# Attention statistics by DRAM: softmax reciprocals turned once for four slots, and row statistics taken in other slots

## The chip, the cores and the metric

The kernel runs on one core of one Trainium2 chip. The metric is the device time of one execution in microseconds (us). TensorE is PE in the rows (PEld its weight loads), VectorE is DVE, ScalarE is ACT, GpSimd is POOL, SyncE is SP; SP issues every transfer of this kernel.

## The reference

The input is x of 4 sequences x 2048 rows x 512 features, float32, with 16 heads of 32 features:

```python
h = layernorm(x)                                   # over the 512 features
q, k, v = (h @ w.T + b for w, b in ((wq, bq), (wk, bk), (wv, bv)))
s = einsum('bhqd,bhkd->bhqk', q, k) * 32 ** -0.5 + bias   # bias is -inf where |i - j| > 128
x = x + (einsum('bhqk,bhkd->bhqd', softmax(s), v) as rows) @ wo.T + bo
y = layernorm(x)
i_scale = max(abs(y)) / 127
q_in = clip(round(y / i_scale), -128, 127)
q_w = sign(wf) * (abs(wf) > 0.5 * mean(abs(wf)))   # three values
x = x + (q_in @ q_w.T) * mean(abs(wf)) * i_scale + bf
```

## The kernel before

**Tiling.** The 8192 rows are 64 blocks of 128. Four blocks are a chunk (`CB = 4`, 16 chunks `c`). The 16 heads are 4 groups of 4 heads. One block with one group is a slot, so a chunk has 16 slots `s` and the kernel has 256 slots `n = c * 16 + s`. Slot `n` takes scores of four heads (128 queries by up to 384 keys each), their softmax without the division, and the turned probabilities of slot `n - 1`. The engines run the same list of slots, each in its own program order, with semaphores between them; nothing else orders the work.

**TensorE in a slot** (`step`, L1213 and on). If `joined(n)`, that is `n % 4 == 1` and `n > 4`, it first runs `attend` for the four slots `n-5` to `n-2`: 96 products of probabilities with values into `o_bank` (L1194). Then `score(n)` (L1160), `turn(n-1)` of heads 0 and 1 (transposes, L1175), the first half of a projection unit (L1081 to L1083), `turn(n-1)` of heads 2 and 3, and the second half of the unit. `PLAN` names the unit of each slot: the slots 8, 9, 11, 12, 13, 15, 0 and 1 have a K or Q unit, 3, 4, 5, 7 a V unit, and 2, 6, 10, 14 an output unit O. A unit writes the one bank `pj` and starts only when the last unit has left it (`unit_free`): K and Q units leave by two ScalarE copies (`keep`, L671 and L673), V units by one VectorE addition (`finish`, L829), O units by `finish_out` (L854) on VectorE. All three stand at the start of the next slot on their engines.

**The division.** VectorE takes `1 / row_sum` of the four heads of slot `n-1` (`invert`, L919, 128x4). GpSimd repeats each column 32 times to a 128x128 tile `spread` (`repeat`, L585). TensorE turns that tile behind the transposes of head 3 (L1179), into the columns behind the probabilities of head 3, and VectorE copies both in one instruction (`copy_odd`, L915, 512 columns instead of 384). After `attend` of four slots VectorE multiplies `o_bank` by the four turned tiles (`normalise`, L937), ScalarE rounds the result (`att_split`, L738), GpSimd takes the rest (L577), and the O unit of the next slot but one, or the next, uses both.

**Row statistics.** For the first layer norm of chunk `c + 2`, SP loads the four blocks one after another into the one tile `x_row` (`load_row`, L383; each load waits for the `bn_stats` of the block before) in the slots 4 to 7, and VectorE takes their statistics (`block_stats`, L806 and L809) at the end of the slots 5 to 8. GpSimd takes the power -1/2 in slot 9 (`rstd`, L508 and L510), TensorE turns the 8 columns in slot 10 (L1232), ScalarE copies them (`keep_stats`, L732), and SP writes these 4 KB to DRAM (L388), waits for that, and reads them back spread over all partitions (L391): `turn_stats`. The x of chunk `c + 2`, 1 MB, is loaded at slot 8 (`load_x`, L379).

**The head.** Ahead of slot 0 the first chunk is normalised and the units X0 to X3, K0 to K3, Q0 and Q1 are run. For chunk 1 SP issues `load_row(1, i)` with other loads between them, and VectorE runs, after `head_low` of K0 and K1, four pairs of `block_stats(j, 1)` and `head_low(HEAD_KQ[2 + j])` (L884). TensorE starts slot 0 once all ten units have left.

**After slot 255** come the last O unit and the second stage: rounding, the ternary product and the final addition over 64 blocks.

## Time and profile before

| | |
|---|---|
| device time, median of 3 runs | 1622.83 us (1622.3 to 1622.85) |
| device time of the profiled execution | 1621.23 us |
| span of its trace | 1619.4 us |
| PE busy | 1575.5 us, 97% |
| DVE, ACT, POOL busy | 1157.9, 1151.8, 684.6 us |
| mean granted TensorE clock | 0.993 |

The span runs from the first to the last instruction of the trace; the device time of the same execution has some 1.8 us around it. Times inside the trace count from the start of the span.

### The profile page before, as it was taken

Reading aid. Unit: us, or ns where it says so; the run is one execution under the profiler, and the core shown is the slowest. Engines: PE = TensorE matmul, PEld = TensorE weight load, DVE = VectorE, ACT = ScalarE, POOL = GpSimd, SP = SyncE. Lnnn points to the kernel's source line nnn. Section 1 sums busy time; section 2 is a strip of 40 time slices with the busy share of each in tenths; the row PEclk is TensorE's granted clock in tenths of the full one; section 3 lists DMA queues with packets and bytes.
Section 4 is the critical chain, followed back from the end, with each engine's and each line's share of the span. In section 5 each row is a group of like instructions: output and inputs, shape, how many; then the busy total and the mean of one; then the engine's idle time right before and its main releaser. Section 6 shows DMA issues by size and latency. Waiting matters only on the chain.

```text
span 1619.4 us, 45150 instructions
## 1 busy us (share of the span) xinstructions
PE 1575.5 (97%) x16289; PEld 1234.7 (76%) x16289; DVE 1157.9 (72%) x3597; ACT 1151.8 (71%) x3084; POOL 684.6 (42%) x787
## 2 busy tenths in 40 slices
PE   8999999999999999999999999999999999998699
PEld 6777787777778787787777787787778788786454
DVE  4767767686767767776677768677676776668687
ACT  4677776767677776767677776777777676767487
POOL 5545353444535353443635354453636344323100
PEclk9999999999999999999999999999999999999799
DMA  6111211121121202112121112112120210100498
GB/s 203 54 52 34 86 35 60 41 65 55 34 73 34 86 15 80 41 44 63 34 86 34 61 41 65 51 32 79 34 87 14 80 41 27 41 28 28 150 393 316
DMA packets 59002, 116.48 MB, mean 72 GB/s; under 512 B 5160, under 2 KB 5280, under 8 KB 58784
## 3 DMA queue, kind: packets, MB, share of 16 engines
q1 hardware_dynamic: 58784, 113.59, 21.2%
q8 instruction: 134, 2.20, 0.6%
q14 instruction: 84, 0.69, 0.1%
HBM read 79.96 MB, written 33.62 MB: 70 GB/s over the span
## 4 chain that ended last, share of the span: by engine, by line
PE 91%; DVE 4%; issue 2%; ACT 1%; POOL 1%; DMA 1%; DVEq 0%; POOLq 0%; ACTq 0%
PE bank L1175 21%; PE bank L1081 15%; PE bank L1083 14%; PE bank L1082 14%; PE bank L1194 10%; PE bank L1160 10%; PE bank L1283 4%; PE bank L1179 2%; PE bank L1280 1%; PE bank L1273 1%; DVE probs_t L915 1%; DVE bn L806 1%; DVE bn_x L863 1%; DMA x_row<-in_L_attn_x_dram 1%; DVE v L829 1%
## 5 line engine op out<-in xcount | busy, mean ns | idle before, releaser
L720 ACT ACTIVATE probs<-probs,neg_max 128x384 f32<-128x384 f32 (+1 forms) x1024 | 609.9, 599 | 21.4 <-DVE neg_max L929 20.4
L929 DVE CUSTOM_DVE_ANT_0 probs<-bank,mask 128x384 f32<-128x384 f32 (+1 forms) x1024 | 509.3, 534 | 56.6 <-PE bank L1160 48.6
L1175 PE MATMUL bank<-ident,probs 128*128 128x128 f32 x2944 | 420.5, 277 | 6.7 <-ACT probs_t L713 3.5
L1175 PEld LDWEIGHTS bank<-ident,probs 128*128 128x128 f32 x2944 | 331.8, 141 | 97.2 <-issue 52.7
L713 ACT COPY probs_t<-bank 128x384 f32<-128x384 f32 (+1 forms) x512 | 237.2, 463 | 215.0 <-PE bank L1175 204.4
L915 DVE COPY probs_t<-bank 128x384 f32<-128x384 f32 (+2 forms) x512 | 312.0, 609 | 91.1 <-PE bank L1179 88.4
L585 POOL COPY spread<-inv_sum 128x128 f32<-128x128 f32 x256 | 74.8, 292 | 642.1 <-DVE inv_sum L919 469.6
L720 ACT ACTIVATION_READ_ACCUMULATOR probs<-probs,neg_max 128x1 f32 x1024 | 194.5, 190 | 0.0
L1194 PE MATMUL bank<-probs_t,v 128*32 128x128 f32 x5888 | 174.2, 274 | 0.8 <-ACT probs_t L713 0.8
L1194 PEld LDWEIGHTS bank<-probs_t,v 128*32 128x32 f32 x5888 | 156.7, 110 | 23.6 <-issue 22.5
L937 DVE TENSOR_TENSOR att<-bank,probs_t 128x512 f32<-128x512 f32 x64 | 44.3, 692 | 174.9 <-PE bank L1194 173.1
L738 ACT CAST att_hi<-att 128x512 fp32r<-128x512 f32 x64 | 39.6, 619 | 156.9 <-DVE att L937 156.9
L1081 PE MATMUL bank<-xt_hi,wk_hi 128*128 128x512 f32 x256 | 111.6, 436 | 9.7 <-DVE v L829 8.6
L1160 PEld LDWEIGHTS bank<-keys_hi,queries_hi 32*128 32x128 f32 x1152 | 53.4, 181 | 85.8 <-issue 81.3
L1160 PE MATMUL bank<-keys_hi,queries_hi 32*128 32x384 f32 (+2 forms) x1152 | 115.0, 403 | 3.7 <-DVE queries_lo L884 3.7
L1081 PE MATMUL bank<-wo_hi,att_hi 128*128 128x512 f32 x256 | 113.3, 442 | 4.4 <-POOL att_lo L577 2.9
L603 POOL TENSOR_TENSOR xt_lo<-x_in,xt_hi 128x512 fp32r<-128x512 f32 x60 | 77.5, 1292 | 86.7 <-ACT xt_hi L680 86.7
L1081 PE MATMUL bank<-xt_hi,wq_hi 128*128 128x512 f32 x256 | 112.2, 438 | 1.0 <-ACTq L675 1.0
L1081 PE MATMUL bank<-wv_hi,xt_hi 128*128 128x512 f32 x256 | 111.8, 437 | 0.3 <-ACTq L675 0.3
L1083 PE MATMUL bank<-xt_hi,wq_lo 128*128 128x512 f32 x256 | 101.9, 398 | 0.0
L1083 PE MATMUL bank<-wo_hi,att_lo 128*128 128x512 f32 x256 | 101.8, 398 | 0.0
L1083 PE MATMUL bank<-wv_hi,xt_lo 128*128 128x512 f32 x256 | 101.2, 395 | 0.0
(135 smaller groups left out, 2999.2 us busy)
## 6 DMA issues: line engine op xcount, KB each, us to landing
x_res<-in_L_attn_x_dram SPq DMA_DIRECT2D x64, 256.0 KB, 2.9
out_dram<-x_res SPq DMA_DIRECT2D x64, 256.0 KB, 2.6
out_dram<-v SPq DMA_DIRECT2D x32, 512.0 KB, 6.8
x_row<-in_L_attn_x_dram SPq DMA_DIRECT2D x60, 256.0 KB, 2.7
x_in<-in_x_turned_dram SPq DMA_DIRECT2D x15, 1024.0 KB, 5.6
ternary<-out_dram SPq DMA_DIRECT2D x15, 512.0 KB, 4.2
probs<-out_dram SPq DMA_DIRECT2D x12, 512.0 KB, 5.9
probs_t<-out_dram SPq DMA_DIRECT2D x12, 512.0 KB, 6.1
```

The lines of the kernel that those rows point to most:

```text
L585: nc.gpsimd.tensor_copy(spread[:, parity, :, :], inv_sum[:, parity, :].unsqueeze(2).to_broadcast([P, HG, DH])).then_inc(spread_done, 1)
L603: nc.gpsimd.tensor_tensor(xt_lo[:, :, cols], x_t[:, :, cols], xt_hi[:, :, cols].bitcast(F32), ALU.subtract).then_inc(x_free, 1)
L713: nc.scalar.copy(probs_t[:, n % JOIN, h * WIN + keys[0] * P:h * WIN + keys[1] * P], t_bank[0][:, keys[0] * P:keys[1] * P]).then_inc(out_ac ...
L720: nc.scalar.activation(probs[:, j, cols], probs[:, j, cols], ACT.Exp, bias=neg_max[:, j:j + 1], scale=-1.0, accum_out=row_sum[:, j:j + 1]) ...
L915: nc.vector.tensor_copy(probs_t[:, n % JOIN, h * WIN + lo:h * WIN + hi], t_bank[1][:, lo:hi]).then_inc(out_dve, 1)
L929: nc.vector.tensor_tensor_reduce(out=probs[:, j, cols], in0=scores[h][:, cols], in1=mask[:, cols], scale=-SCALE, scalar=FAR, op0=ALU.add, ...
L1081: nc.tensor.matmul(dst, stat_hi(t), mov_hi(t), start=(t == 0), stop=False)
L1082: nc.tensor.matmul(dst, stat_hi(t), mov_lo(t), start=False, stop=False)
L1083: last = nc.tensor.matmul(dst, stat_lo(t), mov_hi(t), start=False, stop=(t == KT - 1))
L1160: last = nc.tensor.matmul(scores[h][:, at:at + hi - lo], queries[part, g, rows_q], keys_part[part, g, lo:hi], start=(k == 0 and j == 0), s ...
L1175: last = nc.tensor.transpose(t_bank[h % 2][:, j * P:(j + 1) * P], probs[:, parity * HG + h, j * P:(j + 1) * P], ident[:, :])
L1194: last = nc.tensor.matmul(o_bank[h * DH:(h + 1) * DH, g * P:(g + 1) * P], v[:, k, col:col + DH], probs_t[:, n % JOIN, h * WIN + j * P:h * ...
```

## The change

Six edits. (1) GpSimd's `repeat` and TensorE's transpose of `spread` are gone from all slots; `copy_odd` of head 3 copies only probabilities. (2) `invert` writes into a tile that gathers four slots, 128x16. In each slot `4k`, k from 1 to 63, TensorE turns that tile once into 16 partitions of `o_bank`, behind `turn` of heads 0 and 1; ScalarE copies 16x128 out behind the exponential of head 0 (`keep_sums`); SP writes 8 KB to DRAM, waits, and issues four reads of 64 KB, each spreading one head's 512 numbers over its 32 partitions (`spread_sums`). `normalise` waits for these reads. (3) The last four slots keep the old way: four GpSimd copies, four transposes, one ScalarE copy. (4) Row loads go to the slots 1, 3, 5, 7 and `block_stats` to the end of the slots 2, 4, 6, 8. (5) In the head, all four rows of chunk 1 are loaded at once into four tiles, ahead of `load_x(1)`, and their statistics stand as two, `head_low` of K2, two, and the other `head_low`. (6) The SP program walks all slots, to place `spread_sums` first in slot `4k`.

```diff
-LOAD_SLOT, ROW_SLOT, STAT_SLOT = 8, 4, 10
+LOAD_SLOT, STAT_SLOT = 8, 10
+ROW_SLOTS = {1: 0, 3: 1, 5: 2, 7: 3}
...
-        PT_W = HG * WIN + P
+        PT_W = HG * WIN
...
+        def sums_turned(n):
+            return n // JOIN if n % JOIN == 0 and n > 0 else None
...
@@ sync @@
-            load_row(1, 0)
+            for i in range(CB):
+                sp.dma_start(first_rows[i], x_blocks[:, CB + i, :]).then_inc(row_loaded, 16)
             load_x(1)
-            load_row(1, 1)
             load_weight("o")
-            load_row(1, 2)
...
-            load_row(1, 3)
             turn_stats(1)
...
+            def spread_sums(k):
+                sp.wait_ge(inv_copied, k)
+                flat = out_rows[(k - 1) * P:(k - 1) * P + JOIN * HG * P // D, :].rearrange("a d -> (a d)")
+                sp.dma_start(flat.rearrange("(j p) -> j p", p=P), inv_rows[0:JOIN * HG, :]).then_inc(inv_out, 16)
+                sp.wait_ge(inv_out, 16 * k)
+                sp.wait_ge(att_done, k - 1)
+                for h in range(HG):
+                    part = flat[h * JOIN * P:(h + 1) * JOIN * P]
+                    sp.dma_start(inv_wide[h * DH:(h + 1) * DH, :], part.partition_broadcast(DH)).then_inc(inv_spread, 16)
...
-                for s, kind, i, u in us:
-                    if ROW_SLOT <= s < ROW_SLOT + CB and c + 2 < CHUNKS:
-                        load_row(c + 2, s - ROW_SLOT)
+                for s in range(SLOTS):
+                    if sums_turned(c * SLOTS + s):
+                        spread_sums(sums_turned(c * SLOTS + s))
...
+                    if s in ROW_SLOTS and c + 2 < CHUNKS:
+                        load_row(c + 2, ROW_SLOTS[s])
@@ gpsimd @@
-                    if not (first and s == 0):
-                        repeat(c * SLOTS + s - 1, (s - 1) % 2)
...
-            repeat(BLOCKS * GROUPS - 1, 1)
+            for g in range(JOIN):
+                end_repeat(g)
@@ scalar @@
+            def keep_sums(k):
+                act.wait_ge(inv_turned, k)
+                act.wait_ge(inv_out, 16 * (k - 1))
+                nc.scalar.copy(inv_rows[0:JOIN * HG, :], o_bank[0:JOIN * HG, 0:P]).then_inc(inv_copied, 1)
...
                     exponential(n, parity, 0, keys)
+                    if sums_turned(n):
+                        keep_sums(sums_turned(n))
...
+            act.wait_ge(spread_turned, 1)
+            act.wait_ge(att_done, QUADS - 1)
+            nc.scalar.copy(inv_wide[:, :], banks[0][:, :]).then_inc(spread_kept, 1)
@@ vector @@
-            for j in range(CB):
-                block_stats(j, 1)
-                head_low(HEAD_KQ[2 + j])
+            block_stats(0, 1)
+            block_stats(1, 1)
+            head_low(HEAD_KQ[2])
+            block_stats(2, 1)
+            block_stats(3, 1)
+            for u in HEAD_KQ[3:]:
+                head_low(u)
...
-                if h == HG - 1:
-                    hi = WIN + P
...
-                nc.vector.reciprocal(inv_sum[:, parity, :],
+                if n % JOIN == 0:
+                    dve.wait_ge(inv_turned, n // JOIN)
+                nc.vector.reciprocal(inv_sum[:, :, n % JOIN],
                                      row_sum[:, parity * HG:(parity + 1) * HG]).then_inc(inv_done, 1)
...
-                dve.wait_ge(out_dve, (k + 1) * JOIN * DVE_COPIES)
+                if k + 1 < QUADS:
+                    dve.wait_ge(inv_spread, 16 * HG * (k + 1))
+                else:
+                    dve.wait_ge(spread_kept, 1)
...
-                    if ROW_SLOT < s <= ROW_SLOT + CB and not no_more:
-                        block_stats(s - ROW_SLOT - 1, c + 2)
+                    if s - 1 in ROW_SLOTS and not no_more:
+                        block_stats(ROW_SLOTS[s - 1], c + 2)
@@ tensor @@
-                if h == HG - 1:
-                    pe.wait_ge(spread_done, n + 1)
-                    last = nc.tensor.transpose(t_bank[1][:, WIN:WIN + P],
-                                               spread[:, parity, :, :].rearrange("p h d -> p (h d)"), ident[:, :])
...
                     if joined(n):
                         pe.wait_ge(stat_copied, min(c + 1 + (s > STAT_SLOT), CHUNKS - 1))
+                        pe.wait_ge(inv_copied, n // JOIN)
...
                         turn(n - 1, 1 - parity, 1, keys_before)
+                    if sums_turned(n):
+                        k = sums_turned(n)
+                        pe.wait_ge(inv_done, n)
+                        pe.wait_ge(att_done, k - 1)
+                        nc.tensor.transpose(o_bank[0:JOIN * HG, 0:P], inv_sum[:, :, :].rearrange("p h g -> p (h g)"),
+                                            ident[:, :]).then_inc(inv_turned, 1)
```

## Rows read from the trace of the kernel before

**Rows 1.** The chain that ended last, whole span: shares by line.

```profile
by line: PE bank L1175 20.7%; PE bank L1081 14.8%; PE bank L1083 14.0%; PE bank L1082 13.7%; PE bank L1194 10.2%; PE bank L1160 10.2%; PE bank L1283 3.5%; PE bank L1179 1.7%; issue 1.5%; PE bank L1280 0.9%; PE bank L1273 0.9%; DVE probs_t L
```

**Rows 2.** A window, slot 11 of chunk 6: us, then busy us (instructions) of PE, PEld, DVE, ACT, POOL; PEclk.

```profile
655.42:660.49 5.07, 5.07 (x41) 3.98 (x41) 4.54 (x15) 3.41 (x11) 0.29 (x1) 1.00 0.54 177
```

**Rows 3.** The chain, slots 10 to 12 of chunk 6: start us, us, what.

```profile
651.75 0.11 PE bank L1232
651.86 0.26 PE bank L1081
...
658.99 0.11 PE bank L1179
...
662.02 0.37 PE bank L1081
```

**Rows 4.** Groups by shape: busy us, mean ns | idle before.

```profile
L915 DVE COPY probs_t<-bank 128x512 f32<-128x512 f32 x240 | 165.9, 691 | 81.0 <-PE bank L1179 78.3
L915 DVE COPY probs_t<-bank 128x384 f32<-128x384 f32 x240 | 132.7, 553 | 10.1 <-PE bank L1179 10.1
...
L1179 PE MATMUL bank<-ident,spread 128*128 128x128 f32 x256 | 69.9, 273 | 0.4 <-POOL spread L585 0.4
...
L732 ACT COPY x_row<-bank 8x128 f32<-8x128 f32 x15 | 3.8, 250 | 0.0
```

**Rows 5.** Who waited for whom, 60 to 1400 us: total, times, longest.

```profile
PEld bank L1081 <- DVE v L829: 11.9, 14, 0.9
```

**Rows 6.** The chain into the unit of slot 8, chunk 6.

```profile
637.03 0.59 DVE bn L806
...
637.93 0.58 DVE v L829
```

**Rows 7.** Timeline of ScalarE and VectorE, slots 12 and 13 of chunk 6.

```profile
662.86 0.19 ACT L720 ACTIVATION_READ_ACCUMULATOR probs<-probs,neg_max 128x1 f32 x1
...
663.91 0.48 ACT L713 COPY probs_t<-bank 128x384 f32<-128x384 f32 x1 [0.27 <-PE bank L1175]
...
668.53 0.69 DVE L937 TENSOR_TENSOR att<-bank,probs_t 128x512 f32<-128x512 f32 x1 [3.48 <-PE bank L1194]
```

**Rows 8.** SyncE: its waits (total, times, longest); four issues at the start.

```profile
SPq L391 <- DMA out_dram<-x_row: 15.2, 15, 1.5
...
0.72 1.82 SPq L397 DMA_DIRECT2D x_in<-in_L_attn_x_dram  x4
```

**Rows 9.** DMA issues: KB each, median us from issue to landing.

```profile
x_row<-in_L_attn_x_dram SPq DMA_DIRECT2D x60, 256.0 KB, 2.7
x_in<-in_x_turned_dram SPq DMA_DIRECT2D x15, 1024.0 KB, 5.6
ternary<-out_dram SPq DMA_DIRECT2D x15, 512.0 KB, 4.2
```

**Rows 10.** The head: timeline of PE, DVE, ACT; a window as in rows 2.

```profile
34.85 0.39 PE L1160 MATMUL bank<-keys_hi,queries_hi 32*128 32x256 f32 x4 [3.72 <-DVE queries_lo L884]
...
33.14 0.69 DVE L806 BATCH_NORM_STATS2 bn<-x_row 128x6 f32<-128x512 f32 x1 [2.29 <-DMA x_row<-in_L_attn_x_dram]
...
31.16 0.69 ACT L694 ACTIVATE queries_hi<-bank,bias_q 128x512 fp32r<-128x512 f32 x1
...
36.30:39.70 3.40, 3.40 (x9) 2.62 (x8) 1.08 (x7) 2.20 (x9) 3.40 (x4) 0.51 0.01 4
```

**Rows 11.** Timeline of PE, ACT and DVE, slots 8 to 13 of chunk 15.

```profile
1472.24 0.19 ACT L720 ACTIVATION_READ_ACCUMULATOR probs<-probs,neg_max 128x1 f32 x1
...
1476.29 0.69 DVE L937 TENSOR_TENSOR att<-bank,probs_t 128x512 f32<-128x512 f32 x1 [1.79 <-issue]
...
1491.65 0.19 ACT L720 ACTIVATION_READ_ACCUMULATOR probs<-probs,neg_max 128x1 f32 x1
...
1492.17 0.52 PE L1175 MATMUL bank<-ident,probs 128*128 128x128 f32 x3 [1.56 <-DVE probs_t L915]
...
1495.62 0.69 DVE L937 TENSOR_TENSOR att<-bank,probs_t 128x512 f32<-128x512 f32 x1 [1.44 <-PE bank L1194]
```

More of the change, by code:

```diff
@@ L152, in preln_block_kernel @@
         row_sum = sb("row_sum", [P, 2 * HG], F32)
-        inv_sum = sb("inv_sum", [P, 2, HG], F32)
-        spread = sb("spread", [P, 2, HG, DH], F32)
+        inv_sum = sb("inv_sum", [P, HG, JOIN], F32)
+        inv_wide = sb("inv_wide", [P, JOIN * P], F32)
+        inv_rows = sb("inv_rows", [P, P], F32)
         bn = sb("bn", [P, 2, 6], F32)
@@ L206, in preln_block_kernel @@
         inv_done = sem("inv_done")
+        inv_turned = sem("inv_turned")
+        inv_copied = sem("inv_copied")
+        inv_out = sem("inv_out")
+        inv_spread = sem("inv_spread")
         spread_done = sem("spread_done")
+        spread_turned = sem("spread_turned")
+        spread_kept = sem("spread_kept")
         turned = sem("turned")
@@ L327, in preln_block_kernel @@
         y_out = [v[:, i, :] for i in range(Y_OUT)]
-        wide = spread[:, 0, :, :].rearrange("p h d -> p (h d)")
+        wide = inv_wide[:, 0:P]
+        end_spread = x_row[:, :].rearrange("p (g h d) -> p g h d", g=JOIN, h=HG)
         int_rows = [att[:, i, :, :].rearrange("p g r -> p (g r)").bitcast(BF16)[:, j * D:(j + 1) * D]
@@ L345, in preln_block_kernel @@
         bias_f = kq
+        first_rows = [x_row[:, :], kq[:, :], x_res[:, 1, :], att[:, 1, :, :].rearrange("p g r -> p (g r)")]
         def stats_turned(c, s):
@@ L431, in step @@
                 us = units(c, first, last)
-                for s, kind, i, u in us:
-                    if ROW_SLOT <= s < ROW_SLOT + CB and c + 2 < CHUNKS:
-                        load_row(c + 2, s - ROW_SLOT)
+                for s in range(SLOTS):
+                    if sums_turned(c * SLOTS + s):
+                        spread_sums(sums_turned(c * SLOTS + s))
+                    if not any(t == s for t, _, _, _ in us):
+                        continue
+                    kind, i, u = next((kind, i, u) for t, kind, i, u in us if t == s)
+                    if s in ROW_SLOTS and c + 2 < CHUNKS:
+                        load_row(c + 2, ROW_SLOTS[s])
                     if s == STAT_SLOT and c + 2 < CHUNKS:
@@ L578, in low, with end_repeat @@
                                         ALU.subtract).then_inc(att_low, 1)
-            def repeat(n, parity):
-                pool.wait_ge(inv_done, n + 1)
-                pool.wait_ge(turned, count((n - 1) * HG))
-                hold(pool)
-                nc.gpsimd.tensor_copy(spread[:, parity, :, :], inv_sum[:, parity, :].unsqueeze(2).to_broadcast([P, HG, DH])
+            def end_repeat(g):
+                pool.wait_ge(inv_done, BLOCKS * GROUPS - JOIN + g + 1)
+                nc.gpsimd.tensor_copy(end_spread[:, g, :, :], inv_sum[:, :, g].unsqueeze(2).to_broadcast([P, HG, DH])
                                       ).then_inc(spread_done, 1)
@@ L803, in block_stats @@
                 if k > 0:
-                    dve.wait_ge(row_loaded, 16 * ((k - 1) * CB + i + 1))
+                    dve.wait_ge(row_loaded, 16 * ((k - 1) * CB + (i + 1 if k > 1 else CB)))
                     dve.wait_ge(stat_out, 16 * (k - 1))
-                nc.vector.bn_stats(bn[:, i % 2, :], x_row[:, :] if k > 0 else x_in[:, i, :]).then_inc(bn_done, 1)
+                source = x_in[:, i, :] if k == 0 else first_rows[i] if k == 1 else x_row[:, :]
+                nc.vector.bn_stats(bn[:, i % 2, :], source).then_inc(bn_done, 1)
                 dve.wait_ge(bn_done, k * CB + i + 1)
@@ L935, in normalise @@
                 dve.wait_ge(pv_done, k + 1)
-                dve.wait_ge(out_dve, (k + 1) * JOIN * DVE_COPIES)
+                if k + 1 < QUADS:
+                    dve.wait_ge(inv_spread, 16 * HG * (k + 1))
+                else:
+                    dve.wait_ge(spread_kept, 1)
                 nc.vector.tensor_tensor(att[:, b % 2, g:g + JOIN, :],
                                         o_bank[:, g * P:(g + JOIN) * P].rearrange("p (g r) -> p g r", r=P),
-                                        probs_t[:, :, HG * WIN:PT_W], ALU.mult).then_inc(att_done, 1)
+                                        inv_wide[:, :].rearrange("p (g r) -> p g r", r=P), ALU.mult).then_inc(att_done, 1)
             def step(c, half, first, last, phase):
@@ L1256, in _ @@
                 turn(last_slot, 1, h, END)
+            pe.wait_ge(spread_done, JOIN)
+            for g in range(JOIN):
+                last = nc.tensor.transpose(banks[0][:, g * P:(g + 1) * P],
+                                           end_spread[:, g, :, :].rearrange("p h d -> p (h d)"), ident[:, :])
+            last.then_inc(spread_turned, 1)
             attend(last_slot)
```

1 line of the change is left out of this document (added).

## The prediction

> **What bounds the kernel now.** On the page TensorE is busy 97% of the span. Next I read the chain that ended last, by line: nearly all of its share is TensorE's, in many small lines [rows 1]. An edit is therefore worth what it takes out of TensorE's own sequence, plus the holes in it that it closes, minus the holes it opens. One slot, by a window: 5.07 us, TensorE busy for all of it at full granted clock [rows 2]. In the chain of that slot the transpose of `spread` holds 0.11 [rows 3]. Its own duration is 273 ns [rows 4], but the next matmul starts behind it after 0.11: the price on the path is 0.11, not 0.27. Then the waits between 60 and 1400 us, for holes. One repeats: 14 times, 0.85 us each, the weight load of a unit waits for the V addition [rows 5]. The chain at such a place, slot 8, shows why: at the end of slot 7 VectorE does the statistics of an O unit and then a `block_stats`, from 637.03, so the V addition starts only at 637.93 [rows 6]. Last, the head and the last chunk, where TensorE idles for VectorE [rows 10, 11].
>
> **The transposes of `spread`.** 252 of 256 leave the slots, four stay at the end. The chain puts 1.7% of 1619.4 on the 256 [rows 1], 0.1075 each, 27.1 for 252. Eight of them are in the last eight slots, where TensorE waits for others and their 0.9 is no gain: 26.2 us off. GpSimd's copies lie beside TensorE's work and are worth nothing.
>
> **The new transposes.** 63 with 16 columns. The nearest row is the turn of the eight statistics columns, 0.11 in the chain at 651.75 [rows 3]. In slot 12, with no such turn, the first product of the unit takes 0.37, because it waits for ScalarE's two copies of the K unit before; in slot 10, behind the turn, it takes 0.26 [rows 3]. The turn lies inside that wait. The slots 0 and 12 have such a K or Q unit before them (31 of the 63): taken at nothing. The other 32 pay 0.11: 3.5 us on. Bounds 0 and 63 x 0.11 = 6.9.
>
> **The shorter copy.** `copy_odd` of head 3 goes from 691 to 553 ns [rows 4], 0.14 less on VectorE per slot, beside TensorE's unit: nothing on the path where units run. In the last eight slots it is in the chain; I take 0.14 for some six: 0.8 us off.
>
> **The moved statistics.** `block_stats` 2 goes from slot 7 to slot 6, so slot 7 keeps only the O unit's statistics, as slot 3 has them now, and the waits name no hole in slot 4. VectorE gains the 0.90 from 637.03 to 637.93 [rows 6] and another 0.14 from the copy, against a hole of 0.85. All 14 holes should close: 11.9 us off [rows 5]. Before, slots 5 and 6 carried a `block_stats` without a hole, so slots 2, 4 and 6 should as well; slot 8 has one now. On SyncE the row loads move ahead of and between the O unit's store and load; they wait only for the `block_stats` of the slot before, so none still stands in front of `spread_sums` at slot 4k. The loads of slots 1 and 8 come behind `spread_sums`, some 3 us later in their slots; 1 MB needs 5.6 [rows 9], and `load_x` is first used in slot 14. If this cover were gone, a late row would hold VectorE at the end of slot 2, up to 2.7 [rows 9] in 14 chunks; I take nothing.
>
> **The new wait.** This is the risk. In slot 4k ScalarE copies the turned sums behind the exponential of head 0, whose read starts at 662.86. The next instruction can start at 662.95 and takes 0.25 as the statistics copy does [rows 4], so the sums are out at T = 663.20. `normalise` now starts at 668.53, when the 96 products end [rows 7]. The round trip has 5.3 us. SyncE's part: the write and the wait for it. 15 such waits make 15.2 us, 1.01 each, behind an issue of 0.31 to 0.46 [rows 8]; 1.4. Three more issues before the last read leaves: four loads were issued in 1.82, 0.46 each [rows 8]; 1.4. The last read, 64 KB: no row has that size. A line through 256 KB in 2.7 and 1 MB in 5.6 gives 2.0; the spread read of 512 KB, in 4.2, is the upper end [rows 9], the write of 4 KB, 1.4, the lower. I take 2.0, since the data is an eighth of that of the 512 KB read. T + 1.4 + 1.4 + 2.0 = T + 4.8, 0.5 ahead of the need. If it is late, `maximum`, the exponentials and `att_split` stand behind `normalise` on VectorE and ScalarE. ScalarE has 0.27 idle before its second copy [rows 7], so about 0.3 of lateness is absorbed; what is beyond reaches TensorE in the slot after, through `keep`. ScalarE's own new copy, 0.25, goes into the same 0.27 of slot 4k.
>
> The row has a write to DRAM confirmed 1.0 us behind its issue [rows 8]. The Trainium skill speaks against so short a way: the page "DMA: Bandwidth & Descriptors", section "Anatomy of one DMA — SWDGE (gpsimd) path", gives a fixed cost of about 2.0 us per transfer, mostly the receipt from the target memory, heaviest for HBM. By that rule, write and last read would take 2.0 and 2.15, an estimate from the page, so the sums would arrive at T + 5.6, 0.3 late, at the edge of what is absorbed; if nothing were absorbed, 61 times 0.3 would put the time at 1604.
>
> **The last chunk.** Its slots 8 and 12 have no unit, so less lies between ScalarE's copy and `normalise`. Slot 12: the read starts at 1491.65, the copy is out at 1492.0, the sums arrive at 1496.8, `normalise` ran at 1495.62 [rows 11]: 1.2 late. Slot 8: 1472.24, out at 1472.6, there at 1477.4, against 1476.29 [rows 11]: 1.1 late. TensorE waits for others there, so I pay both and round up to 2.4 us on; bounds 0 and 4.
>
> **The head.** TensorE starts slot 0 at 34.85 behind a hole of 3.72: Q1's `head_low` stands on VectorE behind the fourth `block_stats`, which gets its row only at 33.14 [rows 10]. Now all four rows are asked for before K0 starts. 1 MB needs 5.6 [rows 9], and VectorE comes to them after the `head_low` of K1, behind 24 products. The last `head_low` then follows ScalarE's 31.16 + 0.69 [rows 10] and takes 0.75, so slot 0 starts at 32.65, 2.2 earlier. In the present trace TensorE runs behind that hole for 3.4 us at a granted clock of 0.51 [rows 10], its level of 1.2 GHz: 3.4 x 0.49, 1.6 us lost. The hole that is left is 1.5. A hole of 1.56 at 1492.17 in the last chunk [rows 11] had no slow products behind it, so I take the 1.6 as gained. 3.8 us off; bounds 0 and 4.5.
>
> **Sum.** -26.2 + 3.5 - 0.8 - 11.9 + 2.4 - 3.8 = -36.8. The profiled execution's own time is 1621.23, giving 1584.4; the median of the runs shown lies 1.6 above it: 1586.0. The four transposes and the ScalarE copy at the very end lie beside the last copies and `attend`: nothing.
>
> **Rivals.**
> - The reads are somewhat late. For: four reads in a row, and only 0.5 to spare. Against: the queues are idle then. With a landing of 3.1 they are 0.6 late, 0.3 beyond what is absorbed, 61 times: 18 us, 1604. Chance 0.12.
> - The reads are late enough to turn the sign. The last one lands like the 512 KB spread read, 4.2 [rows 9]: 1.7 late, 1.4 paid, 61 times, 85 us: 1671, slower. It decides from a landing of 3.4 on (0.6 a group eats the 36.8). Against it: the size. Chance 0.08.
> - ScalarE becomes the pace. After nine units of a chunk `keep` follows closely on the last exponential; a slot of 4.96 instead of 5.07 may not be had there. 9 x 16 x 0.11 = 16 are then not gained, and the new copy adds up to 2: 1604. For: in slot 12 TensorE already waits for it [rows 3]. Against: busy 3.41 of 5.07 [rows 2]. Chance 0.10.
> - The moved statistics do not do what they seem to: the hole of slot 8 stays, or goes to another slot. 11.9 are missing: 1598. Chance 0.07.
>
> **How the numbers follow.** The forecast has 0.63; its own range is 1580 (new transposes free, no lateness in the last chunk) to 1593 (all new transposes paid, head gains nothing). The range to 1604 takes in the fourth, the third and half of the first rival, about 0.86. What a measurement can tell from no change is 0.2%, 3 us. All cases but the second are faster; a little of that is left for sizes between: 0.89 faster, 0.02 same, 0.09 slower.
>
> **What would show it.** Slots of 4.96 us in the chain, 5.07 where the new turn stands behind a V unit; no wait of a unit for the V addition at slot 8; `normalise` still released by TensorE's 96 products and not by a transfer, outside slots 9 and 13 of the last chunk; slot 0 starting near 32.7 at full granted clock. A wait of `normalise` for the reads of `inv_wide` some 60 times in the list of waits would make the prediction wrong.

## The result

The changed kernel takes 1611.01 us in the median of six runs (1603.76 to 1615.26), the kernel before beside it 1622.46 (1620.31 to 1622.85): a ratio of 0.9929, with an interval of 0.9917 to 0.9942. It is 11.4 us faster, where 36.8 were forecast, and 1611 lies above the forecast's range, which ends at 1604. The profiled execution took 1610.56 us, 1608.8 of them the span.

**The chain after**, by engine and by line, answers to [rows 1]. L1219, L1125 to L1127, L1204 and L1234 are the transposes of the probabilities, the units, the scores and `attend`.

```profile
PE 84%; DMA 6%; ACT 3%; issue 2%; DVE 2%; SPq 1%; POOL 0%; DVEq 0%; POOLq 0%; ACTq 0%
PE bank L1219 20%; PE bank L1125 14%; PE bank L1127 13%; PE bank L1126 13%; PE bank L1204 10%; PE bank L1234 8%; PE bank L1335 4%; DMA out_dram<-inv_rows 3%; DMA inv_wide<-out_dram 3%; SPq L448 1%; ACT probs L746 1%; PE bank L1325 1%; DVE att L981 1%; ACT probs_t L739 1%; PE bank L1332 1%
```

TensorE's share of the chain is 84%, and two transfers that did not exist before hold 6%. They are the 8 KB write of the sums and the reads into `inv_wide`. The waits of VectorE and SyncE (total, times, longest) name the place:

```profile
DVE att L981 <- DMA inv_wide<-out_dram: 111.8, 28, 6.0
DVE att L981 <- PE bank L1234: 106.6, 36, 3.6
...
SPq L448 <- DMA out_dram<-inv_rows: 85.6, 63, 3.1
```

In 36 of 64 groups `normalise` (L981) waits for the 96 products, as it did before [rows 7]; in 28 it waits for the reads. Yet the issues to landing (KB each, median us) are as forecast, 1.4 for the write and 2.0 for a read:

```profile
inv_wide<-out_dram SPq DMA_DIRECT2D x252, 64.0 KB, 2.0
...
out_dram<-inv_rows SPq DMA_DIRECT2D x63, 8.0 KB, 1.4
```

So the typical transfer was right. What the median does not show is its spread. Call group k the four slots 4k - 4 to 4k - 1: their sums are turned in slot 4k, and `attend` and `normalise` use them at the start of slot 4k + 1. **Two groups side by side** in the timeline of SyncE, VectorE and TensorE. First group 28, undisturbed: write to first read 1.39, `normalise` released by the products that end at 681.36.

```profile
676.22 0.34 SPq L443 DMA_DIRECT2D out_dram<-inv_rows  x1
677.61 1.73 SPq L448 DMA_DIRECT2D inv_wide<-out_dram  x4
...
681.43 0.69 DVE L981 TENSOR_TENSOR att<-bank,inv_wide 128x512 f32<-128x512 f32 x1 [3.62 <-PE bank L1234]
...
678.53 2.83 PE L1234 MATMUL bank<-probs_t,v 128*32 128x128 f32 x96
```

Then group 27. The write takes until 654.73, 3.22 after its issue and not 1.4; the products end at 656.65, `normalise` starts at 659.09, 2.44 late. ScalarE's `att_split` (L769) stands behind it, and TensorE idles for ScalarE's copy.

```profile
651.51 0.34 SPq L443 DMA_DIRECT2D out_dram<-inv_rows  x1
654.73 1.72 SPq L448 DMA_DIRECT2D inv_wide<-out_dram  x4
...
653.82 2.83 PE L1234 MATMUL bank<-probs_t,v 128*32 128x128 f32 x96
...
659.09 0.69 DVE L981 TENSOR_TENSOR att<-bank,inv_wide 128x512 f32<-128x512 f32 x1 [5.99 <-DMA inv_wide<-out_dram]
...
659.82 0.62 ACT L769 CAST att_hi<-att 128x512 fp32r<-128x512 f32 x1 [4.62 <-DVE att L981]
...
660.96 0.98 PE L1219 MATMUL bank<-ident,probs 128*128 128x128 f32 x6 [1.38 <-ACT probs_t L739]
```

**Lateness** is below the start of `normalise` minus the end of the 96 products. Summed over the groups that are late by more than 0.15 it is 38.5 us, in 28 groups. Two things go with it.

The first is a third kind of traffic on the same 16 DMA engines. The page lists it, and the page of before had 134 such packets:

```profile
q8 instruction: 133, 2.18, 0.5%
```

These are packets of 16 KB, each busy for 0.9 to 1.6 us. From one to the next TensorE has in the mean 242 of its 32,189 recorded instructions (16,089 products and 16,100 weight loads), with a spread (standard deviation) of 15% of that; counted in VectorE's or ScalarE's instructions the spread is 45% and 38%. So they go with TensorE's instructions, and I take them for the fetch of its code; e7 bears this out. Most groups have 482 to 484 such instructions, nearly two packets' worth, so the packets drift slowly against the groups. From the packet records, where a packet begins after the write's issue and what became of the group:

```
packet begins, us   what happened (changed kernel)             groups
0.75 to 1.15        write to first read 2.8 to 3.5, not 1.40   13 16 27 29 31 32 43 44 47 57 59 60
1.1 to 2.1          four reads issued in 2.0 to 2.7, not 1.72  8 24 25 26 40 41 42 45 46 48 58 61 62
3.2 to 3.9          first read to normalise 4.4 to 5.1, not    1 17 49 56 63
                    3.4 to 4.0
over 4.2, or none   1.40 and 1.72 (late only 33, an edge)      28 groups, such as 2 3 4 6 7 9 to 12
```

The first line holds 22.0 of the 38.5 us. Groups 5, 34 and 55 have write to first read at 2.0 to 2.2, with a packet of another queue (8 KB) beside the write; 30 (1.69, with a packet of code that ends before the write's own packets) and 52 (reads issued in 1.91) fit no line.

The place of the packet does not decide by itself: group 48 has one at 1.12, and its write is not touched. The write's own packets show what does. It is 16 packets of 512 B, each followed by one of 4 B. In an undisturbed group all 16 begin by 0.99 us after the issue, the last 4 B by 1.02, and SyncE issues the first read 0.4 us after that. In each of the twelve groups of the first line 15 of them do so too, and the 16th begins when the packet of code ends, to within 0.02 us:

```
group   packet of code   last 512 B begins   last 4 B   first read issued
28      none by then     0.99                1.01       1.40
48      1.12 to 2.43     0.99                1.01       1.40
31      0.75 to 1.69     1.68                1.74       2.76
13      1.07 to 2.21     2.20                2.25       3.31
27      1.14 to 2.15     2.14                2.21       3.22
43      1.10 to 2.43     2.42                2.49       3.50
```

So one of the sixteen stands behind the packet of code and waits for its end, 0.7 to 1.4 us. The rest, 1.0 to 1.15 us and not 0.4 from the last 4 B to the first read, is in all twelve and is not explained.

The second thing is the edge of a sequence (groups 1, 16, 17, 32, 33, 48 and 49). The window has two key blocks there, and the products that `normalise` waits for are 64 and not 96. They end 4.1 to 4.3 us after the write's issue, elsewhere 5.1 to 5.3 (4.9, 3.5 and 4.5 for groups 60, 62 and 63, in the last chunk).

After two of the latest groups, 13 and 32, the granted clock falls as well. A window behind group 32 (us, then busy us of PE, PEld, DVE, ACT and POOL, PEclk) shows TensorE busy at 0.50, its 1.2 GHz level, for 3.4 us, after it had waited for the late group:

```profile
777.00:780.40 3.40, 3.40 (x21) 2.41 (x20) 0.96 (x5) 2.56 (x8) 0.55 (x1) 0.50 0.00 0
```

So a late group can cost more than its lateness: by the starts of `attend`, group 13, 2.97 us late, costs 3.7.

The rest went as forecast. The wait of a unit for the V addition [rows 5] is not in the list of waits any more. Slot 0 starts at 32.69 behind a hole of 1.56 [rows 10]:

```profile
32.69 0.39 PE L1204 MATMUL bank<-keys_hi,queries_hi 32*128 32x256 f32 x4 [1.56 <-DVE queries_lo L921]
```

From one start of `attend` to the next, undisturbed groups are shorter than before by what the terms say: 0.33 us from group 8 to 9 and 0.31 from 12 to 13 (four old transposes gone, the new one in a slot behind a V unit), 0.43 from 10 to 11 and 0.44 from 11 to 12 (the new one free), and 1.24 from 9 to 10, where the hole of slot 8 closes. A chunk gains 2.2 to 2.4, where 26.2, 11.9 and 3.5 give about 2.35.

### The profile page after: what moved, and what is told of

It is laid out like the page before. It is cut to its first block, busy times and chain, and to the rows that moved or that the text cites. A ratio compares the mean times of both kernels' runs of the same rounds, so it can differ in the third digit from the quotient of the medians.

```text
span 1608.8 us, 44885 instructions
## 1 busy us (share of the span) xinstructions
PE 1559.6 (97%) x16089; PEld 1214.5 (75%) x16100; DVE 1120.7 (70%) x3597; ACT 1156.4 (72%) x3148; POOL 614.6 (38%) x535
## 4 chain that ended last, share of the span: by engine, by line
PE 84%; DMA 6%; ACT 3%; issue 2%; DVE 2%; SPq 1%; POOL 0%; DVEq 0%; POOLq 0%; ACTq 0%
PE bank L1219 20%; PE bank L1125 14%; PE bank L1127 13%; PE bank L1126 13%; PE bank L1204 10%; PE bank L1234 8%; PE bank L1335 4%; DMA out_dram<-inv_rows 3%; DMA inv_wide<-out_dram 3%; SPq L448 1%; ACT probs L746 1%; PE bank L1325 1%; DVE att L981 1%; ACT probs_t L739 1%; PE bank L1332 1%
## 5 line engine op out<-in xcount | busy, mean ns | idle before, releaser
L1219 PE MATMUL bank<-ident,probs 128*128 128x128 f32 x2944 | 425.0, 279 | 22.4 <-ACT probs_t L739 20.7
L1219 PEld LDWEIGHTS bank<-ident,probs 128*128 128x128 f32 x2944 | 332.4, 141 | 120.3 <-issue 77.5
L954 DVE COPY probs_t<-bank 128x384 f32<-128x384 f32 (+1 forms) x512 | 275.8, 539 | 69.4 <-PE bank L1219 68.8
L981 DVE TENSOR_TENSOR att<-bank,inv_wide 128x512 f32<-128x512 f32 x64 | 44.3, 692 | 218.5 <-DMA inv_wide<-out_dram 111.8
L769 ACT CAST att_hi<-att 128x512 fp32r<-128x512 f32 x64 | 39.7, 620 | 191.3 <-DVE att L981 191.3
L1234 PE MATMUL bank<-probs_t,v 128*32 128x128 f32 x5888 | 174.9, 274 | 0.1
L1234 PEld LDWEIGHTS bank<-probs_t,v 128*32 128x32 f32 x5888 | 157.4, 110 | 23.2 <-issue 22.8
L587 POOL TENSOR_TENSOR keys_lo<-kq,keys_hi 128x512 fp32r<-128x512 f32 x60 | 78.0, 1300 | 228.0 <-ACT kq L699 228.0
L587 POOL TENSOR_TENSOR queries_lo<-kq,queries_hi 128x512 fp32r<-128x512 f32 x62 | 80.7, 1302 | 170.6 <-ACT kq L699 170.6
L606 POOL TENSOR_TENSOR att_lo<-att,att_hi 128x512 fp32r<-128x512 f32 x64 | 82.6, 1291 | 108.4 <-ACT att_hi L769 108.4
L1125 PE MATMUL bank<-wo_hi,att_hi 128*128 128x512 f32 x256 | 113.8, 445 | 4.2 <-POOL att_lo L606 2.9
L1204 PEld LDWEIGHTS bank<-keys_hi,queries_hi 32*128 32x128 f32 x1152 | 53.7, 183 | 84.0 <-issue 76.1
L1204 PE MATMUL bank<-keys_hi,queries_hi 32*128 32x384 f32 (+2 forms) x1152 | 115.5, 406 | 1.6 <-DVE queries_lo L921 1.6
L1125 PE MATMUL bank<-xt_hi,wq_hi 128*128 128x512 f32 x256 | 111.6, 436 | 0.7 <-ACTq L701 0.3
L1125 PE MATMUL bank<-wv_hi,xt_hi 128*128 128x512 f32 x256 | 111.9, 437 | 0.3 <-ACTq L701 0.3
L1125 PE MATMUL bank<-xt_hi,wk_hi 128*128 128x512 f32 x256 | 110.9, 433 | 1.0 <-POOL wk_lo L544 1.0
L1127 PE MATMUL bank<-wo_hi,att_lo 128*128 128x512 f32 x256 | 102.4, 400 | 0.0
```

Source lines behind the costliest of these rows:

```text
L587: nc.gpsimd.tensor_tensor(lo, kq[:, :], hi.bitcast(F32), ALU.subtract).then_inc(kq_low, 1)
L606: nc.gpsimd.tensor_tensor(att_lo[:, :, :], att[:, parity, :, :], att_hi[:, :, :].bitcast(F32), ALU.subtract).then_inc(att_low, 1)
L954: nc.vector.tensor_copy(probs_t[:, n % JOIN, h * WIN + lo:h * WIN + hi], t_bank[1][:, lo:hi]).then_inc(out_dve, 1)
L1125: nc.tensor.matmul(dst, stat_hi(t), mov_hi(t), start=(t == 0), stop=False)
L1127: last = nc.tensor.matmul(dst, stat_lo(t), mov_hi(t), start=False, stop=(t == KT - 1))
L1204: last = nc.tensor.matmul(scores[h][:, at:at + hi - lo], queries[part, g, rows_q], keys_part[part, g, lo:hi], start=(k == 0 and j == 0), s ...
```

## The experiments

All are the changed kernel with one edit, except the two named "before". The median of before was between 1622.2 and 1623.0 in all of them.

### The wait alone: e1

`normalise` multiplies by the bias rows and waits for no read; all transfers stay, and SyncE waits for the reads where it waited for `normalise`. The output is therefore not divided by the sums (only the last group is).

```
-                if k + 1 < QUADS:
-                    dve.wait_ge(inv_spread, 16 * HG * (k + 1))
-                else:
+                if k + 1 == QUADS:
                     dve.wait_ge(spread_kept, 1)
...
-                                        inv_wide[:, :]....
+                                        (inv_wide if k + 1 == QUADS else bias_v)[:, :]....
```

> The changed kernel, but normalise multiplies by the tile of the V bias instead of the reciprocals (the output is then not the reference's), and does not wait for the reads; the turned sums are still copied, written and read back each time, and SyncE waits for them before it writes their place in DRAM again. Theory 1 (the loss against the forecast is the wait for the round trip alone, with lateness of 38 us summed over 28 of 63 groups): 1583 to 1590 us. Rival A (the loss lies elsewhere: the moved statistics give nothing, or ScalarE sets the pace): stays near 1605 to 1611 us.

1581.8 us (1578.96 to 1583.12), ratio 0.9744 (0.9729 to 0.9758), just below what Theory 1 has. The wait for the reads costs 29 us, and everything else together gives 41, a little more than forecast. The transfers, which all stay, show no cost of their own. VectorE's wait before `normalise`, all 64 times for the products:

```profile
DVE att L980 <- PE bank L1234: 183.1, 64, 3.6
```

### The statistics alone: e2_stats, e2_slots

The kernel before, with the rows' statistics moved in the slots and the head (e2_stats), or in the slots only (e2_slots):

```
-LOAD_SLOT, ROW_SLOT, STAT_SLOT = 8, 4, 10
+LOAD_SLOT, STAT_SLOT = 8, 10
+ROW_SLOTS = {1: 0, 3: 1, 5: 2, 7: 3}
```

> The kernel before with the moved row statistics and the loads of the head alone. Theory 1: the 14 holes of 0.85 us in slot 8 close (11.9) and slot 0 starts some 2.2 us earlier at full clock (3.8): 1622.5 - 15.7 = 1607, between 1604 and 1610 us. Rival A: 1618 us or more.

> The kernel before with the statistics of the rows moved to slots 1, 3, 5 and 7, but with its head as it was. With the head too it took 1607.5 (15.4 us less than before). Theory 1, as predicted: the slots give 11.9 us and the head 3.8: 1611 (1609 to 1613). Rival, the head gives most: 1615 to 1619.

Both: 1607.55 (1607.26 to 1607.85), ratio 0.9905 (0.989 to 0.992). Slots only: 1611.4 (1610.04 to 1612.88), ratio 0.9931 (0.9916 to 0.9946). By the medians the slots give 10.8 us (forecast 11.9), the head 3.9 (forecast 3.8). The granted clock blurs the split: two of the four runs with slots only have 0.990 (1612.3 and 1612.88), two 0.993 (1610.04 and 1610.49), as have all four runs with both. Between runs at 0.993 the head gives 2.7, and the slots then 12.0. Moving four loads and their statistics alone gives what the whole change gives.

### The fetches moved: e7

```
-            warm(WARM_FIRST)
+            warm(22)
+            for _ in range(87):
+                nc.tensor.transpose(banks[0][0:DH, 0:DH], ident[0:DH, 0:DH], ident[0:DH, 0:DH])
```

> The changed kernel with 128 more TensorE instructions ahead of the first product (22 of the 45 warming transposes stay, and 87 of 32x32 stand beside them); nothing else is touched. Seen so far: the 133 packets of the instruction queue, 16 KB each, come once in about 242 of TensorE's instructions in the records, so they would be TensorE's own code. A group of four slots has 503 of those, so the packets drift slowly against the groups, and where one falls on the write of the sums the reads are late: groups 27 to 33, 42 to 48 and 56 to 63 of the changed kernel. Theory 1, the packets of code delay the small transfers: 128 more instructions move the packets by half their distance, so the late groups are others: 27 to 31 and 43 to 47 and 57 to 60 come in time, and new ones come about seven groups beside them; groups 16, 17, 32, 33, 48 and 49, where the window is shorter, can stay late. The time stays within 10 us of the changed kernel's 1611. Theory 2, the lateness belongs to the place in the program (another transfer, ScalarE or VectorE late there): the same groups are late as before the shift, same time.

1603.86 us (1602.5 to 1606.71), ratio 0.9887 (0.9872 to 0.9902), although the edit itself makes the head 3.2 us longer. Nothing in the steady part was edited, and the late groups are others. Group 43 in the changed kernel, with 3.50 from write to read:

```profile
1019.23 0.34 SPq L443 DMA_DIRECT2D out_dram<-inv_rows  x1
1022.73 1.72 SPq L448 DMA_DIRECT2D inv_wide<-out_dram  x4
...
1026.11 0.69 DVE L981 TENSOR_TENSOR att<-bank,inv_wide 128x512 f32<-128x512 f32 x1 [5.29 <-DMA inv_wide<-out_dram]
```

The same group in e7, with 1.41:

```profile
1020.96 0.34 SPq L443 DMA_DIRECT2D out_dram<-inv_rows  x1
1022.37 1.72 SPq L448 DMA_DIRECT2D inv_wide<-out_dram  x4
...
1026.16 0.69 DVE L981 TENSOR_TENSOR att<-bank,inv_wide 128x512 f32<-128x512 f32 x1 [3.61 <-PE bank L1236]
```

Groups 41 to 47 and 56 to 59 are now in time or nearly; 3, 4, 7, 9 to 12, 14, 15, 20 to 23, 36 to 39 and 50 to 54 are late instead. By Theory 2 the same groups would be late. The packets themselves come at the same counts of TensorE's instructions as before (in the mean 3 apart), so against the program they stand 128 instructions earlier, half a distance: they follow the number of instructions. (The expectation's 503 instructions a group is too high; most have 482 to 484.) One part of Theory 1 did not come: 27 and 31 are late still, and 28 now is, with a packet at 3.7 to 4.4, on the reads. The writes behave as in the changed kernel: groups 3, 4, 7, 49 and 63 have a packet 1.05 to 1.4 after the issue and need 3.1 to 3.6 to the first read, and in each the 16th packet of the write begins as the packet of code ends. Groups 6, 18, 19, 20, 35 and 36 have one at 1.2 to 1.4 as well, but none of the 16 behind it, and need 1.40. Groups 9 to 15, with a packet at 3.4 to 4.0, are 0.8 to 1.0 late. 43 groups are late here, by 45.5 us together, more than in the changed kernel, but mostly by under 1 us each. That costs less than few large ones: up to the 64th `attend`, and without the longer head, 3.8 us less (table below). Another 3.2 of the profiled executions' difference lies behind it, in the second stage, where the granted clock is 0.94 here and 0.91 in the changed kernel.

### Another path for the sums: e4, and e4 again

No DRAM write and no wait for it: four reads go from the rows in SBUF to all partitions.

```
-                sp.dma_start(flat.rearrange("(j p) -> j p", p=P), inv_rows[0:JOIN * HG, :]).then_inc(inv_out, 16)
-                sp.wait_ge(inv_out, 16 * k)
...
+                for g in range(JOIN):
+                    part = inv_rows[g:g + 1, :]
+                    part = bass.AP(part.tensor, part.offset, [[JOIN * P, HG], [0, DH], [1, P]])
+                    sp.dma_start(inv_wide[:, g * P:(g + 1) * P], part).then_inc(inv_spread, 16)
```

> The changed kernel without the write to DRAM and the wait for it: the four reads go from the 16 partitions in SBUF straight to the 128 partitions, one for each of the four slots, in packets of 512 B. Theory 1: the sums arrive 1.4 us earlier, which covers the late groups but those at the edges of a sequence: 1586 to 1593 us. Rival B (four reads of 128 small packets land later than 64 KB in 2 KB packets, 3 us or more instead of 2.0): 1600 us or more.

> The variant that reads the sums from SBUF once more, beside the one moved at the edges: 1590.6 as before (1589 to 1592). Rival: its three rounds were off by more than 2 us.

1590.6 us (1586.22 to 1592.16), ratio 0.9798 (0.9778 to 0.9817); again, 1591.81 (1587.26 to 1592.19), ratio 0.9806 (0.979 to 0.9822). Both lie in what Theory 1 has. From first issue to `normalise` it takes 5.2 to 5.5 at the edges, where nothing else holds it, more than the 4.8 of the way over DRAM (see e6), but nothing in it waits for a single small transfer. A packet of code that begins 1.0 to 1.8 us into it, in 24 groups, makes none late by more than 0.3 that isn't at an edge or in the last chunk. What is left is the edges: group 1 is late by 1.4, groups 16, 17, 32, 33, 48 and 49 by 1.0 to 1.2, group 62 by 1.6; elsewhere only group 7 is late by more than 0.3 (0.46). Group 17 (SyncE, VectorE, TensorE):

```profile
415.65 2.28 SPq L446 DMA_DIRECT2D inv_wide<-inv_rows  x4
...
420.82 0.69 DVE L979 TENSOR_TENSOR att<-bank,inv_wide 128x512 f32<-128x512 f32 x1 [2.22 <-DMA inv_wide<-inv_rows]
...
417.80 1.95 PE L1232 MATMUL bank<-probs_t,v 128*32 128x128 f32 x64
```

### One read in place of four: e5

```
-                for h in range(HG):
-                    part = flat[h * JOIN * P:(h + 1) * JOIN * P]
-                    sp.dma_start(inv_wide[h * DH:(h + 1) * DH, :], part.partition_broadcast(DH)).then_inc(inv_spread, 16)
+                whole = bass.AP(flat.tensor, flat.offset, [[JOIN * P, HG], [0, DH], [1, JOIN * P]])
+                sp.dma_start(inv_wide[:, :], whole).then_inc(inv_spread, 16)
```

> The changed kernel with one read of 256 KB in place of the four of 64 KB. The read leaves at once instead of after three more issues (1.3 us less) and lands in 2.7 to 2.9 instead of 2.0: the sums arrive some 0.5 us earlier. Theory 1: late groups lose 0.5 each of their lateness, 1597 to 1606 us. Rival C (the number of transfers does not matter, only that a DRAM round trip is made): 1611 us.

1704.84 us (1695 to 1711), ratio 1.0499 (1.0458 to 1.054): slower by 82. Both theories missed. The issue takes 0.55 instead of 1.72, but the read arrives later than the last of four. Group 27, with nothing else in the queue:

```profile
683.03 0.55 SPq L447 DMA_DIRECT2D inv_wide<-out_dram  x1
...
688.16 0.69 DVE L980 TENSOR_TENSOR att<-bank,inv_wide 128x512 f32<-128x512 f32 x1 [4.95 <-DMA inv_wide<-out_dram]
```

It takes 5.13 from the issue, against 3.4 from the first of four (e6). In both kernels it is 128 packets of 2 KB. In the packet records those of one read begin 1.4 to 4.6 us after the issue, about 25 in half a microsecond, and those of four reads 0.95 to 2.9 after the first issue, about 34 in half a microsecond. That is the 1.7 us; why one read starts later and runs slower is not shown. `normalise` waits for it in all 63 groups:

```profile
DVE att L980 <- DMA inv_wide<-out_dram: 323.4, 63, 7.7
```

### The round trip made longer: e6

The write is done twice in sequence.

```
-                sp.wait_ge(inv_out, 16 * k)
+                sp.wait_ge(inv_out, 32 * k - 16)
+                sp.dma_start(flat.rearrange("(j p) -> j p", p=P), inv_rows[0:JOIN * HG, :]).then_inc(inv_out, 16)
+                sp.wait_ge(inv_out, 32 * k)
```

> The changed kernel with the write of the sums done twice in sequence before the reads, which adds one write and its completion, 1.4 us and a wake of SyncE (1.7 together), to each of 63 round trips. Nothing is left out. It prices lateness by itself: without it the round trip ends 0.5 us ahead, so each group is late by about 1.2 us and those late already by 1.7 more: 63 x 1.2 + 38 = 114 us of lateness. Theory 1, a late us costs 0.75 us, as 38.5 us of lateness cost 29: 1660 to 1675. Theory 2, small lateness is absorbed by what VectorE and ScalarE are ahead, and only the large ones of the fetches cost: 1625 to 1645.

1707.48 us (1707.11 to 1732.69), ratio 1.0577 (1.0495 to 1.0658). This is well above both expectations, as there was more lateness than forecast and each us of it cost more. Group 10, whose packet of code comes when all has landed:

```profile
271.37 0.34 SPq L443 DMA_DIRECT2D out_dram<-inv_rows  x1
272.77 0.34 SPq L445 DMA_DIRECT2D out_dram<-inv_rows  x1
274.16 1.72 SPq L450 DMA_DIRECT2D inv_wide<-out_dram  x4
...
277.59 0.69 DVE L983 TENSOR_TENSOR att<-bank,inv_wide 128x512 f32<-128x512 f32 x1 [3.51 <-DMA inv_wide<-out_dram]
...
273.87 2.83 PE L1236 MATMUL bank<-probs_t,v 128*32 128x128 f32 x96
```

The two writes take 2.79, the reads 3.43 to `normalise`, which is 0.89 late. Without the second write the round trip is 4.8 and ends 0.5 ahead of the products: the forecast's "T + 4.8, 0.5 ahead", measured. But all other groups are late by more (153.5 us in all, 114 forecast), as a round trip of 6.2 us meets a packet of code more often than one of 4.8. Seven groups (9, 10, 13, 14, 15, 26 and 28) have no packet of code that begins from the first write to 5.57 us behind it. They are late by 0.9 to 1.3, the other 56 by 1.5 to 4.6. The last `attend` of the chunks starts 125.7 us later than in e1: 0.82 us for each us of lateness. A part of it is the clock: up to there it has twelve stretches of 3.4 us at a granted clock of 0.50, e1 one; at half the clock the eleven more are up to 19 us.

### Normalise moved back: e9, e8

In VectorE's order, `normalise` goes behind two maxima and a copy of the next slot (1.6 us), and `att_split` behind ScalarE's second exponential. e9 is the changed kernel so edited, e8 is e4 so edited.

```
-                    if joined(n):
-                        normalise(n // JOIN - 1)
                     if has_previous:
                         invert(n - 1, 1 - parity)
                     maximum(n, parity, 0, keys)
                     maximum(n, parity, 1, keys)
                     if has_previous:
                         copy_odd(n - 1, 1 - parity, 1, keys_before)
+                    if joined(n):
+                        normalise(n // JOIN - 1)
```

> The changed kernel with the same move and nothing else: the multiplication behind two maxima and a copy, the split on ScalarE behind the second exponential. Theory 1, the round trip of the sums lacks slack only: of 38.5 us of lateness in 28 groups about 1.6 us is covered in each, which leaves some 8 us (groups late by 1.7 to 3.0), so 1585 to 1592. Theory 2, every delay of the multiplication goes through to TensorE by the split and the output product: no gain or a loss, 1610 to 1640.

> The variant that reads the sums from SBUF without the write, with the multiplication moved back in VectorE's order, behind two maxima and a copy of the next slot (about 1.6 us of VectorE work), and with it the split of the attention output on ScalarE behind the second exponential. Nothing is left out. Theory 1, what is left over the 1582 of the kernel that does not wait is the late groups at the sequence edges (9 groups late by over 0.3 us, 12.1 us in all of 19): they are 1.0 to 1.6 us late, so nearly all are covered: 1580 to 1585. Theory 2, the later multiplication takes away what the low part of the attention output (GpSimd) has as slack before the output product: then a new wait of TensorE for the low part shows, 64 times 0.5 to 1 us: 1600 to 1640.

e9: 1593.46 us (1591.9 to 1595.35), ratio 0.9817 (0.9801 to 0.9834), 17.5 below the changed kernel, though 1.5 above Theory 1's 1585 to 1592: slack is what lacked. e8: 1589.66 (1588.38 to 1591.92), ratio 0.9799 (0.9784 to 0.9813), no better than e4, where 1580 to 1585 was expected. The table of starts (below) shows why: `normalise` waits for no read there, and still e8 loses 0.12 us in each group against e1. The move is not free, and its cost took what the edges gave back.

### Normalise moved back at the edges only: e10

e4 with the move of e8 in slots 1 and 5 of a sequence's first chunk and slot 13 of the last chunk: `edge = phase == 0 and s in (1, 5) or last and s == 13`.

> The variant that reads the sums from SBUF, with the multiplication and the split moved back only at the sequence edges: in slots 1 and 5 of a sequence's first chunk and in slot 13 of the last chunk. Nothing is left out. Seen so far: moved in every group, the attend work drifts by 0.12 us a group against the unmoved one (0.48 a chunk, 7 us by the last chunk), while the unmoved one loses about 1 us at each of the four edges and 2 us in the last chunk. Theory 1, the two add up by group: the 4 us of the edges and the 2 us of the last chunk are gained and nearly no drift is paid: 1584 to 1587. Theory 2, the drift is no price of the move but what comes after any late group: 1588 to 1591, as both variants gave.

1581.87 us (1580.44 to 1586.49), ratio 0.9756 (0.9739 to 0.9773), below the 1584 to 1587 of Theory 1. This computes the whole reference, is 41 us faster than before and 29 faster than the change, and takes as long as e1, which does not wait at all. In the medians it gains 9.9 over e4's repetition, more than expected; in the profiled executions 5.4 (spans of 1585.3 and 1579.9), 3.8 of them up to the 64th `attend`. The rest goes with the granted clock, in which the runs of one kernel differ too: e4's at 1591.5 to 1592.2 us have 0.990, at 1586.2 and 1587.3 they have 0.994; e10's at 1586.49 has 0.991, the other three 0.995 and 0.996. At nearly the same clock the move is worth 3 to 5 us. In the trace it is stretches at 0.50 in the last chunk and at the start of the second stage: 17 us of them in e10, 20 and 27 in the two of e4. Whether the move itself causes that is not shown.

**The starts of `attend`**, from TensorE's timeline, as us behind e1 (which starts at 54.8, 237.5, and so on); groups 16 and 17, 32 and 33, 48 and 49 lie at sequence edges; e4 is its first profiled execution. This is the bill of each kernel by place:

```
group          1     9    13    17    25    29    33    41    49    57    61    64
e1, at us   54.8 237.5 328.8 416.1 598.8 690.1 777.4 960.1 1138.6 1321.3 1412.7 1466.7
changed      0.2   2.3   2.4   7.8   9.4  11.3  15.4  15.9  19.3  20.9  23.9  27.8
e7           3.4  10.5  11.6  13.0  13.6  15.3  16.0  17.6  17.9  21.0  21.1  27.2
e9           1.0   2.1   4.0   4.8   5.8   8.1   9.2  10.2  10.9  12.0  12.7  13.7
e8           0.4   1.4   1.9   2.0   3.0   3.5   3.6   4.6   5.4   6.4   7.1   8.0
e4           0.5   1.2   1.2   1.7   2.1   2.1   2.5   3.1   3.5   4.0   4.0   6.2
e10          0.5   0.6   0.6   0.5   0.5   0.6   0.5   0.5   0.5   0.4   0.5   1.6
e6           0.6  13.2  19.7  24.1  35.8  41.3  52.2  66.4  88.5 102.3 116.7 125.7
```

The changed kernel loses in steps: 5.4 us over groups 13 to 16, 4.1 over 29 to 32, 3.0 over 57 to 60 (to the start of the group after), and next to nothing where none is hit (0.1 over 9 to 12, 0.5 over 33 to 40).

## Why the prediction was wrong

The step that failed is **the new wait**. Its reckoning of one group holds: round trip T + 4.8 against 5.3, 0.5 ahead, measured in e6 and in the undisturbed groups. What failed was to let this one group stand for all 63. It named such a wait some 60 times as its sign of being wrong; 28 were enough. They cost 29 us (e1), and it had put this at 2.4, in the last chunk only.

- **The landing time was taken as one number.** The medians, 1.4 and 2.0, were right. But the write is done only when the last of its 16 packets is, and about twice a group a packet of TensorE's code comes by that one of the 16 can stand behind: 2.8 to 3.5 us then. The packet records show it, and e7: the late groups move with the packets. "The queues are idle then", said against the first rival, looked at the kernel's own transfers only, while the page of before lists 134 packets of code.
- **The edges were missed.** The last chunk was treated by itself, because less lies in its slots, and the same is so at each sequence edge, where the products end 1.0 to 1.2 us sooner. e4 loses 0.4 to 0.5 us at each of those groups; e10 takes it back.
- **The price of lateness.** "What is beyond 0.3 reaches TensorE" is about right where lateness is large (0.82 a us in e6, a part of it the lower clock, which the forecast did not have); of 0.8 to 1.0 about a third is paid (e7, groups 9 to 12: 3.7 late, 1.1 lost).
- **The first rival** had the right mechanism, reads late, and as its sum 1604. It had them all late by 0.6 instead of 28 of them by 1.4 in the mean. The second, which turns the sign, had a landing of 3.4 as its threshold; e5 and e6 show that sign, at a lateness of 2.4 a group in e6. It was nearer than it looked.
- **The 2.0 us of fixed cost.** The Trainium skill gives, in "DMA: Bandwidth & Descriptors", section "Anatomy of one DMA — SWDGE (gpsimd) path", about 2.0 us fixed for a transfer on GpSimd's path. Here SyncE issues the write, and the trace has 1.4 for it in the undisturbed groups and 2.8 to 3.5 in the disturbed ones, so it agrees in neither. The sums were not 0.3 late in every group, as an estimate from that figure had it: 35 of 63 groups were in time.

The other terms held. e1 takes the wait away, and 41.1 us of gain come out, where the forecast has 36.8 with 2.4 of lateness in it, 39.2 without. Moved statistics: -10.8 for -11.9. Head: -3.9 for -3.8, and slot 0 at 32.69 for 32.65; both are uncertain by about 1 us from the clock (e2). ScalarE did not become the pace and the new transposes cost no more than forecast, or e1 would not be at 1581.8. The last chunk was to be late by 1.1 and 1.2; it is late by 1.9 and 1.4, in e4 by 1.6 and 0.1, in its repetition by 1.6 and 1.6.

Open: why the write, once its last packet has begun behind the packet of code, needs 0.6 to 0.75 us more than otherwise; why lateness in e6 costs 0.82 a us and in e7 some 0.5, of which the clock is a part; and whether e10's higher granted clock comes from its edit.

## What to carry to other kernels

A transfer chain with a wait inside and half a microsecond to spare can be late whenever anything else is on the DMA engines; ask for its worst case, count the groups where the cover is shorter, and add the packets of the instruction queue to what can meet it: a small write is done with its last packet, and that one can stand behind 16 KB of code. Where the slack can't be had in all groups, take the confirmed transfer out of the chain (e4), and move the waiting instruction back only where the cover is short (e10). Moved everywhere it saved 17.5 us where 28 groups were late (e9), but nothing where only the edges were (e8). Four reads of a quarter can land before one read of the whole.

## What the hardware showed that was not expected

- Packets of 16 KB come on the instruction queue, one for about 242 of TensorE's recorded instructions. In 12 of the 13 groups where one begins 0.75 to 1.15 us after the issue of an 8 KB write, the write takes 2.8 to 3.5 us to the next issue and not 1.4: 15 of its 16 packets begin by 0.99 us, the 16th when the packet of code ends.
- 128 TensorE instructions more in the head, with nothing edited behind it, moved the late groups, and the median from 1611.0 to 1603.9 us; in the profiled executions some 3 us of the difference are the granted clock of the second stage.
- One read of 256 KB that repeats four rows over 128 partitions needs 5.1 us to its use; four reads of 64 KB, issued one after the other, 3.4. Packets of one read begin later (1.4 us, not 0.95) and at about 25 in half a microsecond, not about 34.
- Four reads from SBUF to SBUF take 5.0 to 5.7 us to their use wherever `normalise` waits for them (e4), more than write and reads over DRAM together (4.8), but hardly vary.
